# Flamingo block with routed experts on one core: another order of the prologue, products of zeros on TensorE, and a semaphore for each cleared tile

## The edit

VectorE clears `zero_row` and `empty` first, then computes the statistics of batch 1 and the layer norms of batches 1 and 2 before `normalise(0)`. TensorE multiplies zeros into an unused PSUM bank, eight times before the constants land and four times after `turn_v(0)`; it computes `scores(0, 0)` ahead of `sumsq(1)`, and the turning of the router weights, `scores(0, 1)`, `sumsq(2)` and `turn_v(1)` follow. ScalarE exponentiates batch 0 ahead of `inv_norms(1)` and `inv_norms(2)`. The empty rows are filled tile by tile, each tile with its semaphore; the scatters of batch 0 wait for tile 0, those of batch 1 for tile 1. Stage `t = 0` is thereby written out ahead of the loops.

```diff
@@ -170,7 +170,8 @@
         s_tg, s_setup, s_pconst, s_row0, s_wrps, s_wrT = (sem("tanh_gates"), sem("setup_dve"), sem("token_numbers"),
                                                   sem("empty_slots"), sem("router_turned"), sem("router_T"))
         s_pads, s_top0 = sem("pads_set"), sem("top_six_cleared")
-        s_zrow, s_init, s_acc0, s_toka = sem("zero_row"), sem("slots_cleared"), sem("acc_zeroed"), sem("add_tokens")
+        s_zrow, s_acc0, s_toka = sem("zero_row"), sem("acc_zeroed"), sem("add_tokens")
+        s_init = [sem(f"slots_cleared{t}") for t in range(TILES)]
         s_st1, s_mv1, s_ve1, s_rstd1 = sem("ln1_stats"), sem("ln1_mv"), sem("ln1_eps"), sem("ln1_rstd")
         s_q, s_sq, s_ss = sem("q_ln"), sem("squares"), sem("sumsq")
         s_lnss, s_rn, s_qkn = sem("ln_sumsq"), sem("rnorm"), sem("qk_normed")
@@ -250,9 +251,10 @@
 
             def clear_slots(i):
 
-                n, (e0, t) = E * TILES // FILLS, (i // TILES * (E * TILES // FILLS), i % TILES)
+                n, t = E * TILES // FILLS, i // (FILLS // TILES)
+                e0 = i % (FILLS // TILES) * n
                 sp.dma_start(slot_dram.rearrange("(e c) w -> c e w", c=SLOTS)[t * P:(t + 1) * P, e0:e0 + n, :],
-                             empty[:, :].unsqueeze(1).to_broadcast([P, n, ROW])).then_inc(s_init, 16)
+                             empty[:, :].unsqueeze(1).to_broadcast([P, n, ROW])).then_inc(s_init[t], 16)
 
             sp.wait_ge(s_row0, 2)
             for i in range(FILLS):
@@ -304,7 +306,8 @@
                 sp.dma_start(out[b], odd[:, b, :]).then_inc(s_out, 16)
             sp.wait_ge(s_out, 16 * B)
             sp.wait_ge(s_acc0, 32)
-            sp.wait_ge(s_init, 16 * FILLS)
+            for t in range(TILES):
+                sp.wait_ge(s_init[t], 16 * FILLS // TILES)
 
 
         @block.tensor
@@ -422,21 +425,30 @@
                                             (x_hi, wsgu_r[:, 0, k, c, :], x_lo, wsgu_r[:, 1, k, c, :]), c == 0, c == KC - 1)
                 last.then_inc(s_shps, 1)
 
+            def keep_busy(n):
+                for _ in range(n):
+                    pe.matmul(bank[3][:, 0:T], zero_row[:, 0:P], zero_row[:, :], start=True, stop=True)
+
+            pe.wait_ge(s_zrow, 1)
+            keep_busy(8)
             pe.wait_ge(s_cst, 16)
             sumsq(0)
             turn_v(0)
+            keep_busy(4)
+            scores(0, 0)
             sumsq(1)
-            pe.wait_ge(s_setup, 2)
-            for t in range(B + 2):
+            pe.wait_ge(s_wr, 16)
+            for c in range(KC):
+                last = pe.transpose(bank[5][:, c * E:(c + 1) * E], wr_sb[:, c * P:(c + 1) * P], ident[0:E, 0:E])
+            last.then_inc(s_wrps, 1)
+            scores(0, 1)
+            sumsq(2)
+            turn_v(1)
+            for t in range(1, B + 2):
                 if t < B:
                     scores(t, 0)
-                if t == 0:
-
-                    pe.wait_ge(s_wr, 16)
-                    for c in range(KC):
-                        last = pe.transpose(bank[5][:, c * E:(c + 1) * E], wr_sb[:, c * P:(c + 1) * P], ident[0:E, 0:E])
-                    last.then_inc(s_wrps, 1)
                 if t == 2:
+                    pe.wait_ge(s_setup, 2)
                     pe.wait_ge(s_wrT, 1)
                 if 1 <= t <= B:
                     pv(t - 1, 0)
@@ -672,19 +684,23 @@
             squares(1)
             act.wait_ge(s_zero, 1)
             copy_v(0)
-            inv_norms(1)
             squares(2)
             act.wait_ge(s_fills0, 3)
-            for t in range(B + 2):
+            exp_scores(0, 0)
+            inv_norms(1)
+            exp_scores(0, 1)
+            act.wait_ge(s_wrps, 1)
+            act.copy(wrT[:, :, :].rearrange("p c e -> p (c e)"), bank[5][:, 0:KC * E]).then_inc(s_wrT, 1)
+            copy_v(1)
+            inv_norms(2)
+            squares(3)
+            for t in range(1, B + 2):
                 if t >= 2:
                     inv_den(t - 2)
                 if t >= 3:
                     exp_logits(t - 3)
                 if t < B:
                     exp_scores(t, 0)
-                if t == 0:
-                    act.wait_ge(s_wrps, 1)
-                    act.copy(wrT[:, :, :].rearrange("p c e -> p (c e)"), bank[5][:, 0:KC * E]).then_inc(s_wrT, 1)
                 if t >= 2:
                     inv_std2(t - 2)
                 if t + 1 < B:
@@ -960,25 +976,25 @@
                 dve.scalar_tensor_tensor(out=x2[:, b, :], in0=bank[6][:, 0:T], scalar=tg[:, 1:2],
                                          in1=x2[:, b, :], op0=ALU.mult, op1=ALU.add).then_inc(s_base, 1)
 
+            dve.memset(zero_row[:, :], 0.0).then_inc(s_zrow, 1)
             dve.memset(logit_pads[:, E:E + 2], PAD).then_inc(s_pads, 1)
             dve.memset(top6[:, :], PAD).then_inc(s_top0, 1)
+            dve.memset(empty[:, :], 0.0).then_inc(s_row0, 1)
+            dve.memset(ones_bf[:, :], -1.0).then_inc(s_setup, 1)
             ln1_stats(0)
             ln1(0)
-            dve.memset(ones_bf[:, :], -1.0).then_inc(s_setup, 1)
-            dve.memset(zero_row[:, :], 0.0).then_inc(s_zrow, 1)
-            dve.memset(empty[:, :], 0.0).then_inc(s_row0, 1)
+            ln1_stats(1)
             dve.wait_ge(s_cst, 16)
             dve.wait_ge(s_row0, 1)
             dve.tensor_scalar(empty[:, R_TOK:R_TOK + 1].bitcast(U32), cst[:, C_TOKEN:C_TOKEN + 1], float(TOKENS), None,
                               ALU.add).then_inc(s_row0, 1)
-            dve.tensor_copy(tri[:, :], cst[:, C_TRI:C_TRI + P]).then_inc(s_setup, 1)
-            ln1_stats(1)
-            normalise(0)
             ln1(1)
             ln1_stats(2)
+            ln1(2)
+            normalise(0)
+            dve.tensor_copy(tri[:, :], cst[:, C_TRI:C_TRI + P]).then_inc(s_setup, 1)
+            ln1_stats(3)
             normalise(1)
-            ln1(2)
-            ln1_stats(3)
             dve.wait_ge(s_tg, 1)
             for t in range(B + 3):
                 slot_keys(t - 3)
@@ -1176,8 +1192,9 @@
             def scatter(b, ks):
                 pool.wait_ge(s_dest, b + 1)
                 pool.wait_ge(s_w, b + 1)
+                if b < TILES:
+                    pool.wait_ge(s_init[b], 16 * FILLS // TILES)
                 if b == 0:
-                    pool.wait_ge(s_init, 16 * FILLS)
                     pool.wait_ge(s_pconst, 1)
                 for k in ks:
                     pool.indirect_dma_start(
@@ -1187,10 +1204,10 @@
             ln1 = (s_mv1, mv1, s_ve1, ve1, s_rstd1, rstd1)
             rstd(0, *ln1)
             rstd(1, *ln1)
+            rstd(2, *ln1)
             pool.wait_ge(s_cst, 16)
             pool.wait_ge(s_fills0, 3)
             pool.tensor_copy(zrow[:, :, R_TOK].bitcast(U32), cst[:, C_TOKEN:C_TOKEN + B]).then_inc(s_pconst, 1)
-            rstd(2, *ln1)
             rstd(3, *ln1)
             for t in range(B + 3):
                 if t + 4 < B:
```

## What the kernel has to compute

```python
def reference(x, ctx, g_xattn, g_ffn, ...):          # x, ctx: (8, 128, 256)
    x = x + tanh(g_xattn) * attention(layernorm(x), ctx, ctx)   # 8 heads of 16 rows, q and k scaled to unit norm
    x = x + tanh(g_ffn) * moe(layernorm(x))
    return x
# attention, per batch and head: softmax(5 * qn^T kn) over 256 keys, then times v
# moe: softmax router over 32 experts, the best 6 for each of 1024 tokens, weights renormalised,
#      every expert has 384 slots, filled in order of token; y = down(silu(gate(x)) * up(x)),
#      plus one shared expert of the same form with twice the width
```

## Where the time went without the edit

| what | value |
|---|---|
| median of three runs | 283.67 us (283.55 to 285.1) |
| the profiled execution: its own time, its span | 286.89 us, 285.1 us |
| mean granted TensorE clock, share of full | 0.953 |
| busy: TensorE, VectorE, ScalarE, GpSimd | 239.7, 206.2, 169.8, 172.4 us |
| TensorE busy in 0 to 30 us | 18.6 of 30 us |
| TensorE busy in 110 to 237 us | 125.3 of 127 us |

### Its profile

How to read it: one execution, slowest core, us unless ns; L and a number is a source line. 1 busy time by engine, 2 the same in 40 slices (tenths; PEclk the granted TensorE clock), 3 DMA queues, 4 the chain that set the end, 5 groups by cost and what they waited for, 6 DMA issues and landing times.

```text
span 285.1 us, 6703 instructions
## 1 busy us (share of the span) xinstructions
PE 239.7 (84%) x2084; PEld 201.1 (71%) x2084; DVE 206.2 (72%) x605; ACT 169.8 (60%) x367; POOL 172.4 (60%) x146
## 2 busy tenths in 40 slices
PE   0477999999989779989999999999999999997000
PEld 0233555555547679978999999999999999996000
DVE  2442187677566665569999999999999999996044
ACT  4358688997662743337667677676676766762000
POOL 3236034777777775002767788776877688888800
PEclk9998999999999889999999999999999999999555
DMA  7999999333336996922999999999999994344477
GB/s 193 259 381 392 373 364 306 126 130 129 129 121 195 335 326 235 288 81 78 218 248 274 263 260 249 258 244 249 252 255 251 261 231 46 43 51 50 42 221 243
DMA packets 61107, 61.64 MB, mean 216 GB/s; under 512 B 6800, under 2 KB 59408, under 8 KB 61072
## 3 DMA queue, kind: packets, MB, share of 16 engines
q1 hardware_dynamic: 49264, 47.04, 52.5%
q0 software_dynamic: 11520, 14.18, 24.4%
q10 hardware_dynamic: 288, 0.00, 0.1%
HBM read 33.40 MB, written 29.88 MB: 222 GB/s over the span
## 4 chain that ended last, share of the span: by engine, by line
PE 69%; issue 6%; ACT 6%; DMA 6%; DVE 5%; POOL 5%; SPq 1%; POOLq 1%; ACTq 0%; DVEq 0%
PE score_ps L392 23%; PE bank L392 15%; PE bank L360 8%; PE score_ps L342 6%; POOL acc L1211 4%; PE bank L318 4%; PE score_ps L478 4%; PE bank L523 4%; DMA acc<-probs,tok_a 3%; ACT probs L621 3%; PE bank L377 1%; DMA arena<-in_ctx_dram 1%; DMA probs<-acc 1%; SPq L301 1%; PE bank L400 1%
## 5 line engine op out<-in xcount | busy, mean ns | idle before, releaser
L1211 POOL DMA_INDIRECT acc<-probs,tok_a x64 | 108.2, 1690 | 51.2 <-DVE tok_a L1090 24.9
L392 PE MATMUL score_ps<-parts_a 128*128 128x352 f32 x256 | 74.2, 333 | 0.4 <-issue 0.4
L392 PE MATMUL bank<-parts_a,parts_b 88*128 88x256 f32 x384 | 61.2, 296 | 1.1 <-DVE parts_b L1068 1.0
L1183 POOL DMA_INDIRECT slot_rows<-zrow,dest x48 | 47.9, 997 | 15.9 <-issue 13.9
L392 PEld LDWEIGHTS bank<-parts_a,parts_b 88*128 88x128 f32 x384 | 49.7, 191 | 1.6 <-issue 1.5
L392 PEld LDWEIGHTS score_ps<-parts_a 128*128 128x128 f32 x256 | 46.6, 188 | 0.6 <-issue 0.6
L392 PE MATMUL score_ps<-parts_a,parts_b 128*128 128x352 f32 x128 | 41.1, 321 | 0.0
L729 ACT ACTIVATE probs<-score_ps 128x176 f32<-128x176 f32 x64 | 20.3, 317 | 33.4 <-PE score_ps L392 33.4
L621 ACT ACTIVATE probs<-score_ps 128x2048 f32<-128x2048 f32 x16 | 30.0, 1876 | 9.5 <-PE score_ps L342 8.8
L1029 DVE TENSOR_TENSOR parts_a<-arena,parts_a 128x704 fp32r<-128x704 f32 x32 | 28.6, 893 | 4.4 <-ACT parts_a L709 0.8
L1083 DVE TENSOR_SCALAR probs<-bank,xs 128x256 f32<-128x256 f32 x64 | 30.4, 474 | 1.0 <-issue 0.6
(11 more groups left out here) (115 smaller groups left out, 379.2 us busy)
## 6 DMA issues: line engine op xcount, KB each, us to landing
slot_rows<-empty SPq DMA_DIRECT2D x4, 2560.0 KB, 19.4
xs<-slot_rows SPq DMA_DIRECT2D x32, 320.0 KB, 4.3
arena<-in_L_ffn_w_gate_dram SPq DMA_DIRECT2D x32, 176.0 KB
arena<-in_L_ffn_w_up_dram SPq DMA_DIRECT2D x32, 176.0 KB
arena<-in_L_ffn_w_down_dram SPq DMA_DIRECT2D x32, 176.0 KB
acc<-zero_row SPq DMA_DIRECT2D x2, 1024.0 KB, 14.1
xs<-in_x_dram SPq DMA_DIRECT2D x8, 128.0 KB, 3.3
arena<-in_ctx_dram SPq DMA_DIRECT2D x8, 128.0 KB, 3.6
```

The costliest lines, as they stand in the source:

```text
L392: mm = pe.matmul(ps, x_part, w_part, start=first and i == 0, stop=last and i == 2)
L1183: pool.indirect_dma_start(out=slot_dram[:, :], out_offset=bass.IndirectOffsetOnAxis(ap=dest[:, b, k:k + 1], axis=0), in_=zrow[:, b, :], in ...
L1211: pool.indirect_dma_start(out=acc_dram[r % 2][:, :], out_offset=bass.IndirectOffsetOnAxis(ap=tok_a[:, e % YR, t:t + 1], axis=0), in_=ysc[: ...
```

## Timing with the edit

The kernel now needs 2.8% less time.

The changed kernel takes 276.67 us in the median of four runs (274.86 to 279.98), against 283.61 us for the kernel before, timed beside it. The ratio is 0.9715, with a 95% interval of 0.9662 to 0.9768, which is 6.6 to 9.6 us of 283.6.

What follows compares the result with a forecast made beforehand. The prediction took waits from engine to engine, not any engine's work, as the bound. The order's 5 to 7 us and up to 1 us from the zero products gave about 6.7 us less: 277.0 us, range 274.3 to 280.7 us.

Steps and rivals of the forecast that it cites:

- The order ends the second exponential of batch 0 at 18 to 20 us instead of 25.19: Stage 0: scores(0, 0) start near 12.3 us instead of 15.31, so exp_scores(0, 1) ends 5 to 7 us earlier.
- What stage 0 gains is handed on unchanged: From the second stage on TensorE and ScalarE repeat a full stage, so the 5 to 7 us pass on.
- The zero products add up to 1 us: Early TensorE products: half of each is clock, so zeros may add up to 1 us if TensorE holds the upper level.
- The norms of batch 2 and the squares of batch 3 ahead of the next exponential: inv_norms(2) and squares(3) now precede exp_scores(1, 0), costing about 1 us, made up within the stage.
- The scatters move with the stages: First scatter follows a stage 3 layer norm; tile 0 is cleared well before 41 us; scatters and shared expert shift together.
- Experts and tail keep their length: Behind the shared expert, the experts and the tail were to take as long as before.
- The way to the other side: Slow zero products delay scores(0, 0), and scatters amid the fills delay slot loads: 285 us; 0.04 for slower by over 0.5%.

## Looking back

### Why the prediction was right, and which of its terms were mis-sized

The main cause of the gain is the order of the prologue. With the new order, the clearing by tile and no zero product the kernel took 0.9757 of the time of before (0.9659 to 0.9854) in one set of runs and 0.9738 (0.9679 to 0.9797) in another; the whole change took 0.9715 (0.9662 to 0.9768) and 0.9705 (0.9642 to 0.9769). With the zero products and the old order it took 0.9947 (0.9899 to 0.9994). Before, the scores of batch 0 stood behind the norms of batch 1 on TensorE and their exponentials behind the norms of batch 1 and squares of batch 2 on ScalarE, while VectorE had the first q and k ready at 12.26 us; the second block of scores stood behind the norms of batch 2 as well. The row of the kernel before:

```profile
11.38 0.88 DVE L811 SCALAR_TENSOR_TENSOR arena<-arena,cst 128x256 f32<-128x256 f32 x2
```

- **The order ends the second exponential of batch 0 at 18 to 20 us instead of 25.19, a gain of 5 to 7 us: right.** Without zero products it ended at 19.91 us, 5.3 us earlier.
- **What stage 0 gains is handed on unchanged: short by 1.5 us.** Still without zeros, the gain had grown to 6.8 us at the second exponential of batch 1 and stayed so to the first scatter (41.66 us against 48.49). In the kernel before, TensorE was idle for 2.1 us, up to 25.33 us; soon after it came back the granted clock fell to the lower level, 1.2 GHz, and products of stage 1 were slow. The windows (length, busy time and count of each engine, granted clock, DMA share, GB/s) and the timeline of the kernel before:

```profile
22.00:25.00 3.00, 1.23 (x16) 0.68 (x9) 1.66 (x6) 2.94 (x4) 1.20 (x1) 1.00 1.06 395
...
27.00:28.00 1.00, 1.00 (x16) 0.39 (x8) 0.00 (x0) 1.00 (x1) 1.00 (x1) 0.50 1.06 389
28.00:29.00 1.00, 1.00 (x9) 0.50 (x2) 0.00 (x0) 0.58 (x1) 0.59 (x1) 0.50 1.06 384
```

```profile
25.33 1.33 PE L342 MATMUL score_ps<-arena 32*128 32x256 f32 x16 [2.10 <-ACT probs L621]
...
26.59 1.94 PE L360 MATMUL bank<-probs,arena 128*32 128x256 f32 x16
...
28.45 1.67 PE L318 MATMUL bank<-arena,cst 128*128 128x512 f32 x2
```

  With the new order, with zeros or without, the same two take 1.07 and 1.12 us, which is 0.87 and 0.55 us less; the scores ahead of them take 1.15 instead of 1.33 us. That is 1.6 us, the size of the growth. With the new order this idle stretch is gone, and the fall with it. That the idle stretch alone made the fall is not shown: with the old order and the zeros TensorE was idle for 2.1 us at the same place, up to 22.99 us, and the products behind it ran at full speed; there too the gain grew by 1.6 us over stage 1, from 2.3 to 3.9. The prediction left this stretch of clock out of its sum without a reason.
- **The zero products add up to 1 us: mis-sized at the front, open in the whole.** At the first scatter they are worth 1.8 us (39.86 against 41.66 us without them; 40.0 against 42.0 in a second pair). The prediction saw that half of each early product is clock, and yet took 1 us for the norm product and two blocks of scores, some 2 us each. The shorter norm product gives 0.5 us of it (the scores start at 11.81 instead of 12.28 us; VectorE is held by the layer norm of batch 2 until 10.6 us), the first block of scores 0.9 us, and the second 0.4 us. The prediction's condition, that TensorE holds the level over its gaps, needed the four products behind the turning of v: without them the second block of scores took 2.09 us again and the first scatter came at 41.3 us. In whole time about 1 us is seen, and not resolved.
- **The norms of batch 2 and the squares of batch 3 ahead of the next exponential cost about 1 us, made up within the stage: right.** The first exponential of batch 1 starts at 20.21 us, 0.8 us after its scores end, and the one behind it starts as soon as its scores are there.
- **The scatters move with the stages, as tile 0 is cleared early enough, and so do the slot loads and the shared expert, which end together: right in outcome, but the two do not end together.** The loads were issued 8.9 us before TensorE turned the slots in the kernel before (113.64 and 122.49 us) and 9.0 us after, so the scatters were not what the experts waited for. The first scatter and the first turn of slots both moved by 8.6 us. With the first scatter held until both tiles were cleared it started at 46.47 us, and yet TensorE turned the slots at 114.08 instead of 113.92 us. The loads came 4.8 us later in that kernel, and it cost 0.2 us; clearing by tile brings nothing of its own, but no slack is left without it.
- **Experts and tail keep their length: right for the experts, unsteady in the tail.** From the first to the last turning of slots it takes 129.3 us before and after. Behind it, the last accumulating DMA followed after 18.0 us before, 14.4 us after, 18.2 us in a second execution of the changed kernel, 16.3 and 14.5 us in two executions without zeros, 14.4 us with the late scatters, and 14.5 us with the old order and the zeros. So the 18.0 us is no property of the old order, and this is why the profiled spans differ by 11.9 us, but the front by 8.6 and the ratio by 8.1 us.
- **The way to the other side, with the zeros at the lower level ahead of the scores and the slot loads late, 285 us: did not come.** The four zero products took 1.89 us and ended 1.2 us before the scores' operands were ready, and the loads were issued 9 us before they were needed.

The sum that the traces support is thus 5.3 us from the order in stage 0, 1.5 us from the clock that no longer falls in stage 1, and 1.8 us from the zeros at the front: 8.6 us. The forecast of 6.7 us came from 5 to 7 and up to 1; the measured ratio says 8.1 us (6.6 to 9.6), the medians 6.9 us. It lies near because the order carried it. Of the two clock terms one was too small and the other missing, so the front gained 1.9 us more than forecast; that the median of the runs comes within 0.3 us of the forecast is in part luck. The 8.6 us are those of one execution of each kernel: in its second one the changed kernel turned the slots at 116.0 us, a gain of 6.5 us.

The Trainium skill, TensorE: Matmul & The Clock Gate, "Part 1: The HAM clock gate", says that "the default state is throttled, and activity releases the throttle." The traces agree: the first real product takes 2.04 us after an idle start and 1.10 us after eight products of zeros.

### What to carry to other kernels

In a pipeline's first stage, order every engine's list by what the first batch needs, and put the next batch's preparations where the engine would wait; here the gain was handed on whole through the stages behind. Read a gap of TensorE twice: as a wait, and for whether the products behind it run at twice their length; here closing the gaps by order brought 6.9 us (4.1 to 9.7) and zeros alone 1.5 us (0.2 to 2.9), and the zeros had to bridge the last gap, too. Before crediting a relaxed wait, compare the time at which its result is ready with the time at which it is used.

### What the runs showed of the hardware

- Products of zeros into an unused bank raise TensorE's clock: the first eight took 6.11 us together, 0.76 us each, the four behind them 1.89 us, 0.47 us each, and the norm product between them took 1.10 us instead of 2.04.
- The granted clock printed for a stretch can read 1.00 while products take twice their time: it reads 1.00 from 7 to 22 us in the kernel before, where the block of scores took 2.09 us (the window's columns as above). It told of falls only once the clock had risen; in these traces the durations of one shape are the safer sign.

```profile
7.00:22.00 15.00, 9.65 (x32) 4.61 (x36) 6.28 (x21) 6.92 (x14) 4.51 (x11) 1.00 0.99 322
```

- The clock can fall while TensorE is busy, for what lay before: with eight zero products it stood idle for 2.92 us, resumed at 11.67 us with scores of 1.15 us, worked on, and then had the granted clock at 0.50 from 14 to 20 us; with four more products in the idle stretch the clock stayed up.
- One program, run twice, shows the fall at the passage to the shared expert in one execution (0.50 at 90 to 92 us) and not in the other; the slots were turned at 115.9 and 114.35 us, 0.4 us of which was there at the first scatter. A difference of this size between single profiles is not by itself the effect of a change.
